# The end of a cross-attention and expert kernel: turns in quarters, expert weights earlier, five product tiles

**Profiler page.** How to read it: one execution, slowest core, us unless ns; L and a number is a source line. 1 busy time by engine, 2 the same in 40 slices (tenths; PEclk the granted TensorE clock), 3 DMA queues, 4 the chain that set the end, 5 groups by cost and what they waited for, 6 DMA issues and landing times.

```text
span 335.7 us, 6461 instructions
## 1 busy us (share of the span) xinstructions
PE 273.3 (81%) x1943; PEld 139.2 (41%) x1947; DVE 180.3 (54%) x434; ACT 227.7 (68%) x364; POOL 84.5 (25%) x137
## 2 busy tenths in 40 slices
PE   2689876998989999998989898978866696799940
PEld 2455544222222222121212222265756586799940
DVE  4798955445354454536353545475983116677722
ACT  4358635899999999999999999725861212455520
POOL 8892402100000000000000004020287204444430
PEclk9999969999999999999999999996997697999985
DMA  6999570011010101010101001796011420011115
GB/s 203 371 401 404 182 159 3 15 30 23 16 31 8 39 0 39 5 34 12 27 12 27 18 21 25 283 319 94 12 48 50 127 79 26 31 33 32 33 33 186
DMA packets 29011, 29.31 MB, mean 87 GB/s; under 512 B 15341, under 2 KB 22913, under 8 KB 28864
## 3 DMA queue, kind: packets, MB, share of 16 engines
q1 hardware_dynamic: 27536, 26.21, 25.9%
q0 software_dynamic: 1456, 2.86, 2.9%
HBM read 21.62 MB, written 7.45 MB: 87 GB/s over the span
## 4 chain that ended last, share of the span: by engine, by line
PE 37%; issue 18%; ACT 16%; DVE 14%; POOL 6%; DMA 3%; another core or an unknown queue 2%; DVEq 2%; ACTq 1%; POOLq 1%; SPq 0%
PE bank L1352 12%; ACT w2T L1054 9%; PE bank L1467 7%; PE bank L1334 6%; PE bank L1475 3%; ACT arenaB L1054 3%; POOL qS L393 2%; DVE arenaC L553 2%; PE bank L1485 2%; PE bank L1240 1%; PE bank L1431 1%; ACT w1T L1080 1%; ACT w2T L1080 1%; DMA x_sb<-in_x_dram 1%
## 5 line engine op out<-in xcount | busy, mean ns | idle before, releaser
L741 DVE TENSOR_TENSOR arenaA<-bank,arenaA 128x512 f32<-128x512 f32 x80 | 55.2, 690 | 77.3 <-PE bank L1352 77.3
L1054 ACT ACTIVATE arenaB<-bank 128x1024 f32<-128x1024 f32 x80 | 77.5, 1021 | 3.4 <-PE bank L1334 1.3
L1054 ACT ACTIVATE w2T<-bank 128x1024 f32<-128x1024 f32 x80 | 76.6, 1030 | 3.6 <-PE bank L1334 3.1
L1334 PE MATMUL bank<-qS,keys 64*128 64x512 bf16 x328 | 62.8, 386 | 10.7 <-ACT w2T L1054 7.6
L1087 ACT ACTIVATE mask_u<-bank,arenaB 128x128 f32<-128x128 f32 x92 | 26.2, 368 | 47.0 <-PE bank L1467 41.3
L1334 PEld LDWEIGHTS bank<-qS,keys 64*128 64x128 bf16 x328 | 15.5, 92 | 98.0 <-ACT w2T L1054 51.3
L1352 PE MATMUL bank<-arenaB,vcur 128*32 128x512 f32 x320 | 42.6, 604 | 2.5 <-DVE vcur L734 2.5
L1352 PE MATMUL bank<-w2T,vcur 128*32 128x512 f32 x320 | 42.6, 605 | 0.2 <-DVE arenaA L741 0.2
L1467 PE MATMUL bank<-arenaB 128*128 128x128 f32 x184 | 28.3, 303 | 11.4 <-DVE arenaB L933 8.6
L418 POOL CAST keep<-flags 128x1 f32 x11 | 2.1, 187 | 138.7 <-DVE arenaC L653 137.2
L1467 PEld LDWEIGHTS bank<-arenaB 128*128 128x128 f32 x184 | 24.4, 207 | 14.0 <-DVE arenaB L933 10.7
(11 more groups left out here) (317 smaller groups left out, 361.6 us busy)
## 6 DMA issues: line engine op xcount, KB each, us to landing
mask_u<-in_L_ffn_w_dram SPq DMA_DIRECT2D x2, 2048.0 KB, 10.4
mask_u<-in_mask_BxSxS_bk_dram SPq DMA_DIRECT2D x6, 560.5 KB, 12.5
ctx_sb<-in_ctx_dram SPq DMA_DIRECT2D x3, 768.0 KB, 13.1
qS<-qparts_dram SPq DMA_DIRECT2D x4, 448.0 KB
mask_u<-in_mask_BxSxS_bk_dram SPq DMA_DIRECT2D x6, 240.0 KB, 10.7
keys_in<-kparts_dram SPq DMA_DIRECT2D x40, 32.0 KB
mask_u<-in_mask_BxSxS_bk_dram SPq DMA_DIRECT2D x1, 1121.0 KB, 7.8
qparts_dram<-arenaA SPq DMA_DIRECT2D x2, 512.0 KB, 8.0
```

The costliest lines, as they stand in the source:

```text
L741: nc.vector.tensor_tensor(a, bank[:, 4 + k % 2, :], a, ALU.add).then_inc(s["ac"], 1)
L1054: nc.scalar.activation(probs[u % 8], bank[:, 2 * (u % 2):2 * (u % 2) + 2, :].rearrange("p a b -> p (a b)"), ACT.Exp, scale=SCALE).then_inc ...
L1334: last = mm(bank[:, 2 * (u % 2) + a, :], keys[rows, g, :], qS[rows, g, cols], start=not hides, stop=True, tile_position=(64 * a, 0))
```

**Starting point.**

| what | us |
|---|---|
| median of the times | 335.31 |
| the profiled execution's own time | 337.44 |
| its span | 335.7 |
| last loop product ends, the sums' turn begins | 218.87 |
| gate begins (line 834) | 232.00 |
| first tile's row products begin (line 1485) | 248.62 |
| longest wait in the first tiles, VectorE idle before 264.32, released by a remote event | 6.63 |
| first four tiles done, VectorE adds b2's part (line 962) | 276.81 |
| fifth tile's first product begins (line 1467) | 279.76 |
| 16 scatters: first starts, last starts | 240.52, 261.90 |

**Computes.**

```python
out = merged @ Wo.T + bo                      # cross attention, added to x
logits = jnp.einsum('bsd,ed->bse', x, gate_w) # x after a layer norm
topk_probs, topk_idx = jax.lax.top_k(jax.nn.softmax(logits), 2)
oh = jax.nn.one_hot(topk_idx, 8)
h = jnp.einsum('bsd,fed,bske->bskf', x, w1, oh) + jnp.take(b1, topk_idx, axis=0)
y = jnp.einsum('bskf,def,bske->bskd', jax.nn.gelu(h), w2, oh) + jnp.take(b2, topk_idx, axis=0)
x = x + jnp.sum(y * topk_probs[..., None], axis=-2)
```

**Modification.**

- The sums are turned by ordinary products with 36 columns of the identity (9 of each 32), in quarters of two query tiles in four banks, and normalised and multiplied by `wo_x` in quarters.
- The turns of the expert weights stand between those quarters on TensorE and on ScalarE (two banks in place of four); ScalarE's wait for the fill transfers stands ahead of the first of them.
- The gate weights' copies go from VectorE to ScalarE, the products with b2 ahead of the first tile, and their addition to the end.
- FIRST is 5: five tiles by products with the zeros and ones, 18 by the rows read back. The table of tiles is worked out after two `places`.

```diff
-FIRST = 4
+FIRST = 5
...
-XS_CUTS = [(FIRST, 6), (0, FIRST), (6, 12), (12, 18), (18, NT)]
+XS_CUTS = [(FIRST, 8), (0, FIRST), (8, 13), (13, 18), (18, NT)]
...
+            normalise(0)
+            normalise(1)
+            normalise(2)
+            dve.wait_ge(s["gxr"], 5)
+            joined(0, 4, 4)
+            normalise(3)
+            joined(4, 6, 0)
+            joined(6, 8, 1)
...
-            for j in range(3, FIRST):
-                places(j)
+            places(2)
             for j in range(FIRST):
+                if j + 3 < FIRST:
+                    places(j + 3)
+                stage(j + 2)
                 if j + 2 < FIRST:
-                    stage(j + 2)
                     slot_rows(j + 2)
                 dve.wait_ge(s["yps"], j + 1)
                 nc.vector.tensor_copy(y_first[:, j, :], bank[:, 4 + j % 2, 0:P]).then_inc(s["yacc"], 1)
-            dve.wait_ge(s["b2ps"], 1)
-            nc.vector.tensor_tensor(x2, x2, bank[:, 6:8, :].rearrange("p a (t d) -> p (a t) d", d=D), ALU.add).then_inc(s["b2ps"], 1)
-            stage(FIRST)
-            stage(FIRST + 1)
...
             nc.scalar.preload_act_table(ACT.Sqrt)
-            for hf in range(2):
-                act.wait_ge(s["cq_ps"], hf + 1)
-                nc.scalar.activation(ctxqT[:, 512 * hf:512 * hf + 512], bank[:, hf, :], ACT.Copy).then_inc(s["cq_sb"], 1)
...
+            act.wait_ge(s["xs_fill"], 16 * len(SPARE))
...
+            expert_weights(0, 4)
+            context_turned(0)
+            expert_weights(4, 6)
+            context_turned(1)
+            expert_weights(6, 8)
+            context_turned(2)
+            expert_weights(8, 10)
+            squares2(0, 2, 2)
+            context_turned(3)
+            squares2(2, 4, 2)
+            squares2(4, 6, 4)
+            squares2(6, 8, 6)
...
+            expert_weights(10, 16)
...
-                        last = nc.tensor.transpose(bank[:, t, gg * P:(gg + 1) * P], accU[:, gg, t * P:(t + 1) * P], ident[:, :])
+                        at = 256 * (t % 2) + 4 * (HD + 1) * gg
+                        last = mm(bank[:, qd, at:at + 4 * (HD + 1)].rearrange("p (j c) -> p j c", c=HD + 1), accU[:, gg, t * P:(t + 1) * P], nine, start=True, stop=True)
...
+            for qd in range(4):
+                sums_turn(qd)
+            expert_weights(0, 4)
+            for qd in range(4):
+                pe.wait_ge(s["u_dve"], 5 * qd + 5)
+                for t in range(2 * qd, 2 * qd + 2):
+                    last = nc.tensor.transpose(bank[:, qd, (t % 2) * P:(t % 2 + 1) * P], ctxq[:, t, :], ident[:, :])
                 last.then_inc(s["cq_ps"], 1)
+                if qd < 3:
+                    expert_weights(4 + 2 * qd, 5 + 2 * qd)
+                pe.wait_ge(s["cq_sb"], qd + 1)
+                for t in range(2 * qd, 2 * qd + 2):
+                    last = mm(bank[:, (4, 5, 0, 1)[qd], 256 * (t % 2):256 * (t % 2) + D + XE], ctxqT[:, t * P:(t + 1) * P], wo_x, start=True, stop=True)
                 last.then_inc(s["at_ps"], 1)
+                if qd < 3:
+                    expert_weights(5 + 2 * qd, 6 + 2 * qd)
+            expert_weights(10, 12)
...
-            expert_weights(0, E)
-            expert_weights(E, 2 * E)
+            expert_weights(12, 16)
...
             pe.wait_ge(s["slot"], 5)
+            b2_products()
             tile_rows(0)
...
-                if j == 1:
-                    b2_products()
```

More of the change, by code:

```diff
@@ L197, in build @@
         ysb = tail[:, 3608:3992].rearrange("p (b d) -> p b d", b=3)
-        offset = arenaA[:, 3264:3264 + FIRST]
         at_tile = arenaA[:, 3104:3104 + 2 * QT * FIRST].rearrange("p (j c) -> p j c", j=FIRST)
-        below_end = arenaA[:, 3168:3168 + 2 * QT * FIRST].rearrange("p (j c) -> p j c", j=FIRST)
-        own = arenaA[:, 3232:3232 + QT * FIRST].rearrange("p (j t) -> p j t", j=FIRST)
+        below_end = arenaA[:, 3200:3200 + 2 * QT * FIRST].rearrange("p (j c) -> p j c", j=FIRST)
+        own = arenaA[:, 3296:3296 + QT * FIRST].rearrange("p (j t) -> p j t", j=FIRST)
+        offset = arenaA[:, 3344:3344 + FIRST]
+        ramp = arenaA[:, 3360:3360 + P]
         token_place = [a.rearrange("p (t q) -> p t q", q=P) for a in (after[:, 2048:3072], arenaA[:, 2080:3104], after[:, 4096:5120])]
         y_first = after[:, 5888:5888 + FIRST * D].rearrange("p (j d) -> p j d", d=D)
-        ramp = after[:, 6400:6528]
-        fill = w1T[:, :, :, :].rearrange("p e a d -> p (e a d)")[:, 1536:1536 + len(SPARE) * ROW].rearrange("p (b c) -> p b c", b=len(SPARE))
+        fill = w1T[:, :, :, :].rearrange("p e a d -> p (e a d)")[:, 1520:1520 + len(SPARE) * ROW].rearrange("p (b c) -> p b c", b=len(SPARE))
         tile_idx = after[0:1, 1024:1216].rearrange("p (j e) -> p j e", e=E)
@@ L458, in _ @@
             nc.gpsimd.tensor_tensor(x_sb[:, :, :], x_sb[:, :, :], bo_all.rearrange("p (a d) -> p a d", a=1).broadcast_to([P, QT, D]), ALU.add).then_inc(s["gxr"], 1)
-            pool.wait_ge(s["u_ps"], 2)
+            pool.wait_ge(s["u_ps"], 4)
             nc.gpsimd.memset(before_b[:, :], 1.0).then_inc(s["tconst"], 1)
@@ L487, in _ @@
                     c = k * QT + t
-                    pool.wait_ge(s["cq_sb" if k else "ln2"], t + 1 + 2 * k)
+                    pool.wait_ge(s["cq_sb" if k else "ln2"], t + 1 + 4 * k)
                     nc.gpsimd.indirect_dma_start(xs_dram, bass.IndirectOffsetOnAxis(ap=slots[:, c:c + 1].bitcast(U32), axis=0),
@@ L780, in _, with normalise @@
             dve.sem_inc(s["dve_at"], 1)
-            for hf in range(2):
[L784 to L794, removed]
+            def normalise(qd):
+                dve.wait_ge(s["u_ps"], qd + 1)
+                U = bank[:, qd, :].rearrange("p (t c) -> p t c", c=256)[:, :, 0:H * (HD + 1)].rearrange("p t (h c) -> p t h c", c=HD + 1)
+                c0 = 5 * qd
+                flag, weight, inv = (after[:, 5120 + 64 * k:5120 + 64 * k + 2 * H].rearrange("p (t h) -> p t h", h=H) for k in range(3))
+                tmp = after[:, 5312:5312 + 2 * D].rearrange("p (t h c) -> p t h c", h=H, c=HD)
+                cq = ctxq[:, 2 * qd:2 * qd + 2, :].rearrange("p t (h c) -> p t h c", c=HD)
+                over = lambda a: a.rearrange("p t (h a) -> p t h a", a=1).broadcast_to([P, 2, H, HD])
+                if qd:
+                    dve.wait_ge(s["u_dve"], c0)
+                nc.vector.tensor_scalar(flag, U[:, :, :, HD], 0.0, None, ALU.is_equal).then_inc(s["u_dve"], 1)
@@ L795, in _ @@
                 dve.wait_ge(s["u_dve"], c0 + 1)
-                nc.vector.scalar_tensor_tensor(weight, flag, float(S2), U[:, :, HD], ALU.mult, ALU.add).then_inc(s["u_dve"], 1)
-                nc.vector.tensor_tensor(tmp.rearrange("p (t h) c -> p t h c", h=H), flag.rearrange("p (t h a) -> p t h a", h=H, a=1).broadcast_to([P, 4, H, HD]),
-                                        vsumB[:, :].rearrange("p (a h c) -> p a h c", a=1, c=HD).broadcast_to([P, 4, H, HD]), ALU.mult).then_inc(s["u_dve"], 1)
+                nc.vector.scalar_tensor_tensor(weight, flag, float(S2), U[:, :, :, HD], ALU.mult, ALU.add).then_inc(s["u_dve"], 1)
@@ L799, in _ @@
+                nc.vector.tensor_tensor(tmp, over(flag), vsumB[:, :].rearrange("p (a h c) -> p a h c", a=1, c=HD).broadcast_to([P, 2, H, HD]), ALU.mult).then_inc(s["u_dve"], 1)
                 dve.wait_ge(s["u_dve"], c0 + 3)
-                nc.vector.tensor_tensor(cq, tmp, U[:, :, 0:HD], ALU.add)
+                nc.vector.tensor_tensor(cq, tmp, U[:, :, :, 0:HD], ALU.add)
                 nc.vector.reciprocal(inv, weight).then_inc(s["u_dve"], 1)
@@ L803, in _, with joined @@
                 nc.vector.tensor_tensor(cq, cq, over(inv), ALU.mult).then_inc(s["u_dve"], 1)
[L804 to L808, removed]
+            def joined(t0, t1, b):
+                dve.wait_ge(s["at_ps"], t1 // 2)
+                ts = slice(t0, t1)
+                o = bank[:, b:b + (t1 - t0) // 2, :].rearrange("p b (u c) -> p (b u) c", c=256)
                 nc.vector.tensor_tensor(lgx[:, ts, :], o[:, :, D:D + XE], gx[:, ts, :], ALU.add).then_inc(s["x2s"], 1)
                 nc.vector.tensor_tensor(x2[:, ts, :], x_sb[:, ts, :], o[:, :, 0:D], ALU.add).then_inc(s["x2s"], 1)
+            normalise(0)
[6 more added lines that the diff above has]
+            joined(6, 8, 1)
             c, d = [0], [0]
@@ L832, in _ @@
             nmean = lgx[:, :, E:XE]
-            dve.wait_ge(s["x2s"], 4)
+            dve.wait_ge(s["x2s"], 6)
             step(nc.vector.tensor_reduce(g1[:, 0, :], raw, axis=AX.X, op=ALU.max))
@@ L889, in _, with normed @@
             nc.vector.tensor_tensor(rows[1][:, :, D:D + 1], soft[:, :, E:XE], g1[:, 3, :].rearrange("p (t a) -> p t a", a=1), ALU.mult).then_inc(s["rdy"], 1)
-            for t in range(1, QT):
-                nc.vector.tensor_scalar(rows[0][:, t, 0:D], x2[:, t, :], lgx[:, t, E:XE], rstd[:, t:t + 1], ALU.add, ALU.mult).then_inc(s["ln2"], 1)
+            def normed(t0, t1):
+                for t in range(t0, t1):
```

(96 more changed lines are left out.)

**Effect.** Run time went up by 3.6%.

The changed kernel takes 348.03 us (median of 12 runs, 342.36 to 352.83) against 337.29 us before (12 runs, 331.36 to 338.91): slower, ratio 1.0358, 95% interval 1.0232 to 1.0485. The ratio leaves disturbed executions out, so it isn't quite the quotient of the medians. The profiled execution has a span of 347.0 us, that of before 335.7 us, 11.3 us less.

What follows compares the result with a forecast made beforehand. One chain sets the end: sums' turn, gate, expert weights' copies, first tile's row products, then 23 tiles. Terms +9 - 4 - 2 - 3 sum to about 0, so 335.5 us was predicted, range 329.5 to 341 us.

Steps and rivals of the forecast that it cites:

- The wait for the fill, near 231 us, holds ScalarE.: Ahead of the context's copies: ScalarE waits for the fill transfers and copies nothing before about 231 us.
- The 36-column products hide behind the fill.: In the sums' turn: the products with 36 identity columns add no time, being covered by the fill.
- Behind the fill 9.7 us to the gate, which starts near 241 us.: Fill to gate: eight weight groups (0.5 us each), short turns (1 us), four wo_x quarters (1 us each), VectorE 0.7; gate 9 us later.
- Behind the gate 4 us come back, and on the tiles 2 and 3 more.: After the gate: VectorE's chain 12.7 us against 16.6; on the tiles, b2's products leave (2.0 us), fifth-tile pause mostly closes (3 us).
- The tile that moves costs 4.3 us in either stage.: Tile moved from second to first stage: costs some 4.3 us in either, read from 292.17 to 296.43 us.
- Slower at 340 us if the scatters start later and lie over more tiles.: First tiles: scatters 9 us later, fifth tile's row products 2 us over a turn; ends at 340 us; slower by over 1%: 0.32.

**Why the prediction was wrong.**

The main cause: the change puts ScalarE's wait for the fill transfers (they fill the empty places in HBM from the buffer that the expert weights are copied into), and behind it the turns of the weights, in front of and between the copies of the context that the gate needs. So the gate starts 12.4 us later (244.42 instead of 232.00 us), and the profiled span ends 11.3 us later. ScalarE's row in the timeline shows 13.48 us idle, ended by the fill. The products with 36 columns that turn the sums are a second delay, nearly as long, that lies beside it and not behind it. With the fill wait alone moved away the kernel took 344.9 us (1.0386 times the kernel before on the same chip) and with transposes alone 346.1 us (1.0383), against 348.0 us (1.0358); both together brought it to 338.7 us (1.0165), and the gate from 26.0 to 19.4 us behind the start of the sums' turn, 6.6 of the 12.9 us between it and the kernel before (13.1 us). What is left of the gate's delay is only in part explained: with the weights and the wait put behind the softmax, and transposes, the gate still started at 17.6 us, and at 16.7 us with the fourth quarter divided earlier as well.

*The wait for the fill, near 231 us, holds ScalarE.* Right: 232.38 us. This was read from the DMA share of the kernel before, full until about 231.3 us, and a line of the diff.

*The 36-column products hide behind the fill.* Right, but by a narrow margin: with the fill wait moved away the gate came only 0.8 us earlier. With transposes instead the gate started equally late, 26.0 us behind the start of the turn; yet in the kernel before these products alone put the gate 6.4 us later (ratio of the times 1.0245). Each of the 32 products is two matmul records, each with a weight load of its own (64 records, 10.48 us); a transpose is one (32 records, 3.71 us). The 36 columns instead of 128 save nothing: at the granted clock of 0.97, 35 records took 4.0 us, 114 ns each, with weight loads in progress for 3.98 us of it, and the transposes took 116 ns each.
The Trainium skill, "TensorE: Matmul & The Clock Gate", section "LDWEIGHTS (loading the stationary operand)", has the load last P / 1.2 ns, P being the columns of the weights, so by estimate 107 ns for 128 columns. The trace's 114 and 116 ns from record to record lie near it; a single load of the transposes is recorded as 138 to 146 ns long.

*Behind the fill 9.7 us to the gate, which starts near 241 us.* Too small: from ScalarE's first copy, as the fill landed, to the gate it took 12.0 us in the changed kernel, and 12.0 to 13.0 us in a second profile of it and in the three variants that keep the weights between the quarters. The sum added up TensorE's work, at about 0.5 us for a group of weights. But the first groups behind the fill took twice that (two groups 1.97 us at 233.03 us, at a granted clock of 0.50, against 1.04 us at 243.68 us, at 1.00), and on the chain TensorE and ScalarE take turns: in a quarter a weights copy of 0.60 us, 0.28 us of the context's copy, 0.73 us of products, and 0.45 us of the next weights' turns add up with their waits to 2.1 us, and ahead of the fourth stand two of ScalarE's squares (0.76 us).

*Behind the gate 4 us come back, and on the tiles 2 and 3 more.* This is the step that failed most. From the gate to the end of the span it took 103.7 us before and 102.6 us after (100.7 us in a second profile of the changed kernel): 1 to 3 us of the 9 came back. The first row products did move up by 3.3 us against the gate, although b2's products now stand ahead of them on the chain (2.68 us), and the pause ahead of the second stage did close: from the last first-stage tile's copy to the stage's first product 0.5 us passed instead of 3.2. But VectorE stands still in between until the 16 scatters are nearly done, whatever the first tiles have reached. The timelines of the kernel before:

```profile
261.90 0.96 POOL L489 DMA_INDIRECT xs_dram<-arenaA,ctx_sb  x1 [0.30 <-issue]
...
264.18 2.71 SPq L334 DMA_DIRECT2D mask_u<-xs_dram  x5
264.32 0.29 DVE L933 COPY arenaB<-bank 128x128 f32<-128x128 f32 x1 [6.63 <-remote]
```

and of the changed kernel:

```profile
273.25 0.96 POOL L489 DMA_INDIRECT xs_dram<-arenaA,ctx_sb  x1 [0.30 <-issue]
...
275.55 2.60 SPq L334 DMA_DIRECT2D mask_u<-xs_dram  x5
276.24 0.29 DVE L942 COPY arenaB<-bank 128x128 f32<-128x128 f32 x1 [7.51 <-remote]
```

The last scatter, SyncE's read-back (which waits for all scatters) and the end of VectorE's wait for a remote event come within 3 us. The scatters need the slots, and these the gate: the wait ends 32.3 us behind the gate in the one, 31.8 us in the other. So where this wait ends hangs on the gate, not on how far the tiles have come. The kernels show it together, in us of their profiled executions; the wait is the last one for a remote event that VectorE has ahead of the second stage:

| kernel | gate, from the start of the sums' turn | gate to the end of the wait | gate to the end |
|---|---|---|---|
| before | 13.1 | 32.3 | 103.7 |
| before, with the products alone | 19.5 | 32.3 | 103.6 |
| changed | 26.0 | 31.8 | 102.6 |
| changed, second profile | 26.7 | 31.9 | 100.7 |
| changed, w2's weights first, fill wait moved away | 25.2 | 31.9 | 98.5 |
| changed, transposes | 26.0 | 31.9 | 102.2 |
| changed, w2's weights first and transposes | 19.4 | 32.0 | 99.9 |
| changed, transposes, weights behind the softmax | 17.6 | 31.6 | 105.0 |
| the same, fourth quarter ahead of the join | 16.7 | 31.8 | 104.9 |

The gate moves by more than 12 us, and the wait ends 31.6 to 32.3 us behind it in all of them; what lies from the gate to the end stays within 98.5 to 105.0 us. The five tiles, b2's products ahead and the early weights together are worth 1 to 5 us there, not 9. With the weights put behind the softmax again that gain is gone: VectorE's longest wait (9.65 and 11.65 us in the two kernels) then lies ahead of the first tile's rows instead of the third's.

*The tile that moves costs 4.3 us in either stage.* A misreading. The chain of the kernel before passes the same line every 4.26 us, but that is two tiles; the timeline of the changed kernel has a tile's first product, the next tile's, and the one after it here:

```profile
307.68 1.16 PE L1502 MATMUL bank<-arenaB 128*128 128x128 f32 x8 [0.20 <-DVE arenaB L942]
...
309.67 1.07 PE L1502 MATMUL bank<-arenaB 128*128 128x128 f32 x8
...
311.93 1.16 PE L1502 MATMUL bank<-arenaB 128*128 128x128 f32 x8 [0.18 <-DVE arenaB L942]
```

So a tile read back costs 2.1 us, and one with row products, undisturbed, 3.6 us (281.98 to 285.55 us from one tile's first product to the next in the changed kernel). By these rows the fifth tile costs 1.4 us more than it saves. Nor did the second stage pay back the tile that left it: 18 tiles took 57.4 us, 19 before took 55.9. Its one long wait for a remote event on VectorE was 3.26 us, against 1.50 us before; no run here shows why.

*Slower at 340 us if the scatters start later and lie over more tiles.* The direction came out, at 348 us, and its mechanism in part: the scatters did start 12.4 us later and VectorE did wait for their end, but hardly longer than before: 7.51 us (9.12 us in a second profile), where the kernel before waited 6.63 us, and 3.35 us ahead of the tile in front. The time passed 340 us because the gate came 12.9 us later instead of 9, and 1 to 3 us came back instead of 9.

What stays open: what the remote event is that VectorE and ScalarE wait for during the scatters. The profile names no engine, and no kernel here takes the scatters away; the row products that VectorE's copy at 276.24 us reads had ended at 268.97 us by the profile. Nor did a run undo the five tiles by themselves.

**What to carry to other kernels.**

A wait moved to the front of an engine's program holds everything that stands behind it there, as it held the context's copies here: before moving it, read from the trace when it is met, and what behind it had not waited until then. When the chain names one long wait, look for what would have ended only a little earlier on another engine; two delays side by side show up only when both are taken away. And a gain counts only if no other wait ends behind it: here most of what the first tiles won between the gate and the end of the scatters was covered by VectorE's wait.

**What the runs showed of the hardware.**

- The granted clock fell to half while TensorE was busy without a gap: 0.50 from 222.40 to 228.90 us of the changed kernel, in which records of the 36-column products filled all 6.50 us, after 4.00 us of the same products at 0.97. With transposes the whole turn, 4.2 us, ran at 1.00; but that turn is over before the clock falls, and it fell there too, some 3 us later: it was 0.50 from 226.00 to 232.00 us of the kernel before, and with transposes in the changed kernel it was 0.50 from 227.60 to 234.20 us, while TensorE did nothing. So with the products the fall came earlier, and no run here shows what makes the clock fall. The columns of the busy time by stretch (busy us and count of PE, PEld, DVE, ACT and POOL, granted clock, DMA share, GB/s) are those of the first fence; the changed kernel, and then the one with transposes and the fill wait moved away:

```profile
218.40:222.40 4.00, 3.98 (x35) 3.98 (x35) 1.82 (x6) 0.49 (x1) 0.00 (x0) 0.97 1.06 377
222.40:228.90 6.50, 6.50 (x32) 6.50 (x32) 3.64 (x12) 0.00 (x0) 0.00 (x0) 0.50 1.12 199
```

```profile
220.30:224.60 4.30, 3.92 (x32) 3.46 (x32) 2.84 (x11) 0.57 (x1) 0.00 (x0) 1.00 1.00 377
```

- So a share of 100% busy on TensorE is no sign that its clock stays up: a record that took 114 ns at the start took 203 ns there (6.50 us by 32).
- ScalarE and VectorE waited for an event that the profile puts down to no engine of the core ("remote") while GpSimd's indirect transfers ran: 11.16 us on ScalarE ahead of 270.42 us and 7.51 us on VectorE ahead of 276.24 us in the changed kernel.
